# Two-layer mixture-of-experts block: the weights' split moved behind the first routing, 71 routed tiles, another ending

**Trace summary.** The page is one execution under the profiler, slowest core; times in us unless marked ns, Lnnn a source line. Parts: engine busy times, 40 slices in busy tenths (PEclk is TensorE's granted clock), DMA queues, the critical chain, the costliest instruction groups (busy, mean ns, idle before and its releaser), DMA issues.

```text
span 868.1 us, 12945 instructions
## 1 busy us (share of the span) xinstructions
PE 718.9 (83%) x4308; PEld 597.7 (69%) x4308; DVE 445.8 (51%) x1082; ACT 353.9 (41%) x925; POOL 442.2 (51%) x511
## 2 busy tenths in 40 slices
PE   3839979898988888967886688968988889889986
PEld 3628868776767777854664476857777767677875
DVE  7798714233333324346999938834332333333456
ACT  3516504333233333447874354713332333333452
POOL 6790233564646554448887350052655556565342
PEclk9978989999999999988999987998999999999997
DMA  9600000111111111031101010010111111111064
GB/s 319 223 0 2 14 24 26 41 38 36 43 34 43 34 40 37 26 105 41 49 14 37 25 37 1 2 37 16 43 37 43 34 40 41 36 44 34 25 183 124
DMA packets 45151, 44.04 MB, mean 51 GB/s; under 512 B 6048, under 2 KB 39840, under 8 KB 44704
## 3 DMA queue, kind: packets, MB, share of 16 engines
q1 hardware_dynamic: 35872, 24.32, 9.2%
q0 software_dynamic: 9216, 18.89, 7.9%
HBM read 27.46 MB, written 15.73 MB: 50 GB/s over the span
## 4 chain that ended last, share of the span: by engine, by line
PE 63%; DVE 17%; another core or an unknown queue 6%; ACT 6%; issue 5%; DMA 1%; POOL 1%; SPq 0%; DVEq 0%; ACTq 0%; POOLq 0%
PE psY L1388 14%; PE psH L1371 7%; PE psG L1239 5%; PE psH L1306 5%; PE psG L1237 5%; PE psG L1238 4%; PE psU L1239 4%; PE psU L1237 4%; PE psU L1238 4%; DVE hr L733 2%; PE psT L1350 2%; DVE rec L1012 2%; DVE hs L733 1%; DVE XN L723 1%
## 5 line engine op out<-in xcount | busy, mean ns | idle before, releaser
L614 POOL DMA_INDIRECT results<-yout,target x144 | 141.6, 983 | 186.2 <-DVE yout L929 144.3
L733 DVE TENSOR_TENSOR hr<-silu,psU 128x512 f32<-128x512 f32 x144 | 98.8, 686 | 260.8 <-ACT silu L1143 112.9
L599 POOL DMA_INDIRECT rows<-tokens,source x144 | 138.9, 965 | 151.3 <-DVE source L877 84.5
L1143 ACT ACTIVATE silu<-psG 128x512 f32<-128x512 f32 x144 | 86.2, 599 | 214.5 <-PE psG L1239 134.7
L1388 PE MATMUL psY<-W,hT 128*128 x1120 | 152.5, 279 | 22.9 <-issue 12.6
L1388 PEld LDWEIGHTS psY<-W,hT 128*128 128x128 f32 x1120 | 136.1, 192 | 33.7 <-issue 21.3
L1136 ACT ACTIVATE hT<-psH 128x512 f32<-128x512 f32 x144 | 85.9, 596 | 118.8 <-PE psH L1371 70.4
L1371 PE MATMUL psH<-ident,hr 128*128 128x128 f32 x576 | 88.1, 276 | 23.4 <-DVE hr L733 20.1
L1371 PEld LDWEIGHTS psH<-ident,hr 128*128 128x128 f32 x576 | 69.9, 141 | 50.5 <-DVE hr L733 30.3
L1237 PE MATMUL psG<-W13H,xTH 128*128 x144 | 69.8, 484 | 10.7 <-DVE xTL L905 10.7
L1306 PE MATMUL psH<-W2S,hs 128*128 128x128 f32 x512 | 67.9, 298 | 10.5 <-DVE hs L733 10.5
(11 more groups left out here) (177 smaller groups left out, 1288.7 us busy)
## 6 DMA issues: line engine op xcount, KB each, us to landing
W<-w_e SPq DMA_DIRECT2D x3, 2048.0 KB, 13.4
tokens<-XN SPq DMA_DIRECT2D x16, 256.0 KB, 3.6
Y<-results SPq DMA_DIRECT2D x32, 128.0 KB, 2.4
YF<-results SPq DMA_DIRECT2D x16, 256.0 KB, 5.0
rows<-tokens,source POOLq DMA_INDIRECT x144
results<-yout,target POOLq DMA_INDIRECT x144
X<-x SPq DMA_DIRECT2D x8, 256.0 KB, 5.5
out<-X SPq DMA_DIRECT2D x8, 256.0 KB, 3.2
```

Of the source, the lines that this page charges most:

```text
L599: pool.indirect_dma_start(rows[:, g % RING, t, :], None, tokens, bass.IndirectOffsetOnAxis(ap=source[:, tile:tile + 1], axis=0))\
L614: pool.indirect_dma_start(results, bass.IndirectOffsetOnAxis(ap=target[:, tile:tile + 1], axis=0), yout[:, g % 2, t, :], None).then_inc(y_ ...
L733: dve.tensor_tensor(hidden, silu[:, s.u % 2, :], psU[:, s.u % 2, :], ALU.mult).then_inc(h_done, 1)
L1143: act.activation(silu[:, s.u % 2, :], psG[:, s.u % 2, :], ACT.Silu).then_inc(silu_done, 1)
```

**Timings so far.**

| what | value |
|---|---|
| time, median of 3 runs | 873.38 us (872.22 to 873.67) |
| the profiled execution, its time and its span | 869.82 us, 868.1 us |
| busy share PE, DVE, ACT, POOL | 83%, 51%, 41%, 51% |
| 70 to 101 us (batches, layer 0): PE, DVE, POOL busy of 31.0 us | 30.61, 25.59, 0.00 us |
| 535 to 567 us (batches, layer 1): PE, DVE, POOL busy of 32.0 us | 31.24, 26.80, 0.00 us |
| 340 to 362 us (routed tiles, layer 0): PE busy of 22.0 us | 22.00 us |
| 827 to 868 us (the ending): PE, DVE, ACT, POOL busy of 41.0 us | 30.85, 24.87, 16.26, 12.42 us |
| mean of one x copy after the transposes (L903) | 691 ns |
| last product of the shared expert (L1306), start and length | 856.80 us, 6.53 us |
| the same product at 835.46 us | 3.74 us |

**Computes.**

```python
def ffn(h):                                   # h: [4096, 128], layer-normalised
    probs = softmax(h @ gate_W.T)             # 8 experts
    top_v, top_i = top_k(probs, 2)            # two experts for each token
    routed = sum over the 2 of top_v * (silu(h @ w1_e) * (h @ w3_e)) @ w2_e    # F = 512
    shared = sum over n of (silu(h @ w1_s[n]) * (h @ w3_s[n])) @ w2_s[n] / 8   # 8 x 64
    return 0.5 * shared + 0.5 * routed
x = x + 0.5 * ffn(layernorm(x))
x = x + attention(layernorm(x))               # cumulative sums, SwiGLU
x = x + 0.5 * ffn(layernorm(x))
```

**Change tried.** GpSimd starts the split only after VectorE's first batch comparison of layer 0. The rows of a layer's first group are transposed two places before the loop of routed tiles: TensorE does it ahead of the last product of the shared expert, VectorE copies them ahead of the last addition. 71 tiles are run, so the last group has 3. At the end GpSimd adds nothing any more: ScalarE scales chunks 0, 2 and 4, TensorE adds the two scaled parts of each by products with the identity into PSUM, VectorE adds the sum to X; VectorE takes five chunks (1, 3, 5, 6, 7) and starts one step earlier.

```diff
+RUN = TOPK * NT // P + E - 1
+LAST = RUN - GT * (GROUPS - 1)
-POOL_CHUNKS = (0, 2, 4, 6)
-DVE_CHUNKS = tuple(c for c in range(CHUNKS) if c not in POOL_CHUNKS)
-HALF_STEP = 25
+PE_CHUNKS = (0, 2, 4)
+DVE_CHUNKS = tuple(c for c in range(CHUNKS) if c not in PE_CHUNKS)
+HALF_STEP = 24
+SCALE_STEP = 25
+SUM_STEP = {28: 0, 30: 1, 32: 2}
+SUM_LAG = 1
...
                     pool.wait_ge(experts_in, 48)
+                    pool.wait_ge(tile_made, 1)
                     for j in range(2 * WPARTS):
...
-            link = Chain(pool, last_link_pool)
-            pool.wait_ge(sh_added, CHUNKS + FRONT[1])
-            for n, c in enumerate(POOL_CHUNKS):
...
-                link.then(pool.tensor_tensor(xs, xs, ys[:, 0, :, :], ALU.add))
...
                 for k in range(SHARED):
+                    if k == front[l] + 6 % FT:
+                        copy_xT(Step.of(0, 2 * GT))
                     if k == done[0]:
                         shared_steps(1)
...
-                pipelined(dve, [(gated_routed, 2), (copy_y, 4), (copy_xT, 0)], TILES_R, 2 * GT,
+                pipelined(dve, [(gated_routed, 2), (copy_y, 4), (copy_xT_later, 0)], RUN, 2 * GT,
                           straight=True)
...
+                    def add_sums(n):
+                        dve.wait_ge(last_summed, n + 1)
+                        chunk = slice(PE_CHUNKS[n] * CH, (PE_CHUNKS[n] + 1) * CH)
+                        xs = X[:, chunk, :].rearrange("p t d -> p (t d)")
+                        dve.tensor_tensor(xs, xs, last_y[n % 2][:, :], ALU.add).then_inc(last_added_sums, 1)
...
+                    if l == 1 and k >= SCALE_STEP:
+                        n, half = divmod(k - SCALE_STEP, TOPK)
+                        if n < len(PE_CHUNKS):
+                            act.wait_ge(yf_in[PE_CHUNKS[n]], 16 * TOPK)
+                            for t in range(PE_CHUNKS[n] * CH, (PE_CHUNKS[n] + 1) * CH):
+                                i = act.activation(YF[:, half, t, :], YF[:, half, t, :], ACT.Copy,
+                                                   scale=gates[:, half, t:t + 1])
...
                     if k < front[l]:
                         in_shared(Step.of(k, 2 * FT))
+                    if k == front[l] + 1:
+                        transpose_rows(Step.of(0, 2 * GT))
                     if 5 <= k < front[l] + 5:
                         out_shared(Step.of(k - 5, 2 * FT))
...
+                def sum_results(n):
+
+                    pe.wait_ge(last_scaled, TOPK * (n + 1))
...
+                    for k in range(TOPK):
+                        i = pe.matmul(last_y[n % 2][:, :], ident[:, :],
+                                      YF[:, k, chunk, :].rearrange("p t d -> p (t d)"),
+                                      start=(k == 0), stop=(k == TOPK - 1))
+                    i.then_inc(last_summed, 1)
```

More of the change, by code:

```diff
@@ L392, in macaron @@
         last_link = sem("last_link")
-        last_link_pool = sem("last_link_pool")
         last_scaled = sem("last_scaled")
         last_added = sem("last_added")
-        last_added_pool = sem("last_added_pool")
+        last_summed = sem("last_summed")
+        last_added_sums = sem("last_added_sums")
         routed_added = sem("routed_added")
@@ L439, in shared_at, with fetched, sent @@
         def shared_at(l, k):
-            return l * (SHARED + TILES_R) + (k if k < front[l] else TILES_R + k)
-        first_routed = [l * (SHARED + TILES_R) + front[l] for l in range(2)]
+            return l * (SHARED + RUN) + (k if k < front[l] else RUN + k)
+        first_routed = [l * (SHARED + RUN) + front[l] for l in range(2)]
+        def fetched(l, g):
+            whole = l * GROUPS // RING + g // RING + 1
+            short = (l if g % RING == (GROUPS - 1) % RING else 0) + (1 if g == GROUPS - 1 else 0)
+            return 16 * (GT * whole - (GT - LAST) * short)
+        def sent(l, par, groups):
+            whole = l * GROUPS // 2 + groups
+            short = 0 if par != (GROUPS - 1) % 2 else l + (1 if groups == GROUPS // 2 else 0)
+            return 16 * (GT * whole - (GT - LAST) * short)
         def wait_apart(eng, semaphore, value):
@@ L480, in _ @@
                 for p in range(2):
-                    sp.wait_ge(y_sent[p], 16 * TILES_R // 2 * (l + 1))
+                    sp.wait_ge(y_sent[p], sent(l, p, GROUPS // 2))
                 if l == 1:
@@ L487, in _ @@
                             sp.dma_start(YF[:, k, chunk, :], results_v[:, k, chunk, :]).then_inc(yf_in[c], 16)
-                    by_pool, by_dve = 0, 0
+                    by_pe, by_dve = 0, 0
                     for c in range(CHUNKS):
-                        if c in POOL_CHUNKS:
-                            by_pool += 1
-                            sp.wait_ge(last_added_pool, by_pool)
+                        if c in PE_CHUNKS:
+                            by_pe += 1
+                            sp.wait_ge(last_added_sums, by_pe)
                         else:
@@ L607, in send_result @@
                     if last and t == 0:
-                        pool.wait_ge(y_sent[g % 2], 16 * GT * (GROUPS // 2 * (l + 1) - 1))
-                    if last and t < GT - 1:
-                        pool.wait_ge(y_part, (GT - 1) * l + t + 1)
+                        pool.wait_ge(y_sent[g % 2], sent(l, g % 2, GROUPS // 2 - 1))
+                    if last and t < LAST - 1:
+                        pool.wait_ge(y_part, (LAST - 1) * l + t + 1)
                     elif last or t == 0:
@@ L619, in _ @@
                     for t in range(GT):
-                        if g < GROUPS:
+                        if g * GT + t < RUN:
                             fetch_row(g, t)
-                        if g >= SEND_LAG:
+                        if 0 <= (g - SEND_LAG) * GT + t < RUN:
                             send_result(g - SEND_LAG, t)
@@ L677, in _ @@
                               at={k: scale_ahead(chunks) for k, chunks in LN_STEPS.items() if k < POOL_END})
-            link = Chain(pool, last_link_pool)
-            pool.wait_ge(sh_added, CHUNKS + FRONT[1])
-            for n, c in enumerate(POOL_CHUNKS):
[L683 to L687, removed]
-                link.then(pool.tensor_tensor(xs, xs, ys[:, 0, :, :], ALU.add))
-                pool.wait_ge(last_scaled, TOPK * n + 2)
-                pool.tensor_tensor(xs, xs, ys[:, 1, :, :], ALU.add).then_inc(last_added_pool, 1)
         @block.vector
@@ L879, in _ @@
                 slots_of()
-                taken = 0
-                for k in range(SHARED):
-                    if k == done[0]:
-                        shared_steps(1)
-                    for _ in range(PLAN[l].get(k, 0)):
-                        batch(taken)
-                        taken += 1
-                    if k == TABLE_STEP[l]:
-                        table()
-                        experts()
-                def gated_routed(s):
-                    gated(hr[:, s.u % 2, :], s, s.i + first_routed[l])
                 def copy_xT(s):
@@ L907, in copy_xT, with gated_routed, copy_xT_later @@
                        .then_inc(xT_done, 1)
+                taken = 0
+                for k in range(SHARED):
+                    if k == front[l] + 6 % FT:
+                        copy_xT(Step.of(0, 2 * GT))
+                    if k == done[0]:
+                        shared_steps(1)
+                    for _ in range(PLAN[l].get(k, 0)):
+                        batch(taken)
+                        taken += 1
+                    if k == TABLE_STEP[l]:
+                        table()
+                        experts()
+                def gated_routed(s):
+                    gated(hr[:, s.u % 2, :], s, s.i + first_routed[l])
+                def copy_xT_later(s):
+                    if s.i > 0:
+                        copy_xT(s)
                 def copy_y_last(par, t):
-                    dve.wait_ge(y_psum, TILES_R * (l + 1) - GT + t + 1)
+                    dve.wait_ge(y_psum, RUN * (l + 1) - LAST + t + 1)
                     if t == 0:
-                        dve.wait_ge(y_sent[par], 16 * GT * (GROUPS // 2 * (l + 1) - 1))
+                        dve.wait_ge(y_sent[par], sent(l, par, GROUPS // 2 - 1))
                     return dve.tensor_copy(yout[:, par, t, :], last_y[t % 2][:, t * D:(t + 1) * D])
                 def copy_y(s):
-                    if isinstance(s.i, int) and TILES_R - GT <= s.i < TILES_R - 1:
-                        copy_y_last(s.u // GT, s.u % GT).then_inc(y_part, 1)
+                    if s.i >= RUN - LAST:
+                        copy_y_last(s.u // GT, s.u % GT).then_inc(y_done if s.i == RUN - 1 else y_part, 1)
+                        return
                     if s.u % GT != GT - 1:
@@ L922, in copy_y @@
                     g, par = s.over(GT), s.u // GT
[L923 to L926, removed]
+                    dve.wait_ge(y_psum, s.i + (RUN * l + 1))
                     if s.past(2 * GT):
-                        dve.wait_ge(y_sent[par], 16 * GT * (s.over(2 * GT) + l * GROUPS // 2))
```

(50 more changed lines are left out.)

**Effect.** New time over old: 1.0029, so close to no change.

The changed kernel took 870.26 us (median of 34 runs, 866.98 to 875.19), the kernel before, run beside it, 868.12 us (863.0 to 873.67): a ratio of 1.0029, 95% interval 1.0014 to 1.0043. It is slower by 0.3%; forecast was faster by 7 us (866 us against the 873.38 us of the three runs then on record). The profiled execution of the changed kernel took 874.71 us, near the upper end of its runs.

What follows compares the result with a forecast made beforehand. In layer 0 the routing was taken to bound, with VectorE and TensorE nearly full in the batches. Terms 5 - 6 - 3 - 2 = -6 us, perhaps -8, against 873.38 us; predicted 866 us, between 848 and 873.

Steps and rivals of the forecast that it cites:

- late split: Layer 0, split moved from routing to batches: 14.7 us gained, 20 lost, a net cost of about 5 us.
- The other parts of the change: Outside the split: one routed tile less 6 us, earlier first-row transposes 3 us, end of kernel 2 us, all gains.
- first rows: Start of routed tiles: transposes, copies and addition leave it; 2.3 us gained in layer 0, under 1 in layer 1.
- one tile fewer: Routed tiles: a tile costs 2.73 us of a full TensorE, and a scatter; 3 us gained per layer, 6 in all.
- The mechanism of the split: Layer 0: a VectorE operation that reads SBUF waits until the GpSimd instruction in flight ends; 2.00 us for one.
- The routing: Layer 0 before the batches: 33.7 us against layer 1's 19.0 without split; the change takes out the 14.7 us difference.
- The batches: Layer 0: about four of 16 pass in the split's 29 us, twelve need some 22 more; 51 us, not 31.
- the rival that the forecast called the strongest: Layer 0: all batch operations wait, TensorE's clock falls; split costs 15 us, ending brings nothing: 878 us. Slower overall: 0.10.
- reads SBUF: Layer 0: any VectorE operation reading SBUF was said to wait for the GpSimd instruction in flight.
- The ending: End of kernel: VectorE's additions stop waiting, TensorE gets three 1.9 us sums; last product starts perhaps 2 us earlier.
- the clock as a possible extra: End of kernel: last product perhaps at full clock, 3.74 us in place of 6.53; total -8 us, not -6.

**Why the prediction failed.**

The main cause of the slower time is the late split. Taken back alone, it brought the changed kernel from 870.90 to 861.39 us, 0.6% under the kernel before; put alone into the kernel before, it brought that from 867.55 to 879.03 us. So it costs 9.5 to 11.5 us, where the forecast had it at 5. The other parts of the change together are a gain, but of 6.2 us (861.39 against 867.55, both with the early split) to 8.1 us (870.90 against 879.03, both with the late one), where the forecast had them at 11. The forecast time of 866 us lies only 4 us off because it was counted from 873.38 us, 5.3 us above the 868.12 us that the kernel before takes in more runs; that nearness is luck.

The trace of the kernel before (span 868.1 us) and the second trace of the changed kernel (span 869.4 us), cut at the same events, give this sum in us. It is one execution each, so the smaller terms are no firmer than the spread that is told with them:

| stretch | before | changed | difference | forecast |
|---|---|---|---|---|
| start to the first instruction of layer 0's table (split) | 99.85 | 110.15 | +10.3 | +5 |
| table to the first routed tile, layer 0 (first rows) | 31.49 | 28.88 | -2.6 | -2.3 |
| first tile of layer 0 to the routing of layer 1 (one tile fewer) | 386.39 | 382.42 | -4.0 | -3 |
| routing of layer 1 to its table | 48.92 | 48.91 | 0.0 | 0 |
| table to the second tile, layer 1 (first rows) | 24.66 | 26.30 | +1.6 | -0.7 |
| second tile to the last copy of a result (one tile fewer) | 237.34 | 234.85 | -2.5 | -3 |
| last copy to the end (other ending) | 39.45 | 37.89 | -1.6 | -2 |
| sum | | | +1.3 | -6 |

- **The mechanism of the split was right; its size, +5 us in the sum, is the step that failed.** The forecast said that a VectorE operation that reads SBUF waits for the split instruction in flight, in the batches as in the routing, and put the net at +5 us: 14.7 us gained in the routing, 20 lost in the batches. In the traces the net is +10.3 us, and both terms were too kind.
- *The routing* got 12.8 us shorter, not 14.7. Without the split it still takes 20.8 to 21 us in layer 0, not the 19.0 of layer 1 that the forecast took over, since VectorE then waits twice for some 2 us, for ScalarE and for TensorE, and in layer 1 once.
- *The batches* got 23.1 us longer in the first trace (53.4 in place of 30.3), not 20. Of these, 20.9 come during the split: up to the fifth batch's products it takes 28.95 us (57.32 to 86.27) in place of 8.0 (69.54 to 77.55). The last 2.15 come after it: TensorE, idle for two thirds of the split's 28.9 us, came back at a granted clock of 0.50, its lower level of 1.2 GHz, with 0.63 us a product in place of 0.39, and its same 161 instructions up to the table took 24.45 us in place of 22.30. The fall of TensorE's clock stood only in the rival that the forecast called the strongest (878 us), not in its sum.
- **Why the batches are the worse place** shows in the counts. About as many VectorE instructions pass during the split in either place: 31 in 29.1 us in the routing of the kernel before, 30 in 28.9 us in the batches. But 25 of the 30 are of the two kinds that wait, and they are short: they make five batches, which take 8.0 us without the split. In the routing longer instructions pass, and products from PSUM and reductions stand between that do not wait, though the reductions read SBUF as well: one took 0.42 us at 38.58 us of the kernel before, in the middle of a subtraction (38.35 to 40.76 us), so the forecast's "reads SBUF" was too wide. What passes there would take about 16 us without the split (an estimate: 29.1 less the 12.8 gained). And TensorE, busy for 17.3 of 33.7 us in the routing, was busy for 30 of 30.35 us in the batches, and starves. The Trainium skill, "SBUF — State Buffer", section "SBUF: two separate sides", describes the port pair that VectorE and GpSimd share as an exclusive lock: a VectorE operation with two SBUF inputs (against a GpSimd operation that reads SBUF, as the split's do), or in a mode that takes both ports, or the GpSimd operation, whichever starts first, has it for the whole instruction. The trace agrees: the comparison of 0.45 us took 2.62 us under a subtraction of 2.36 us, while VectorE's products from PSUM kept their 0.68 us.
- **The first rows** were forecast at 3 us in all, of which 2.3 in layer 0. Layer 0 gave 2.6. Layer 1 was to give under 1 us and cost 1.6: with the early transposes GpSimd's first run of gathers there has 16 instructions, not 12, and VectorE and ScalarE go on only 2.5 to 3.2 us after the run. With a pause after the 12th gather, and nothing else changed, the changed kernel came to 0.9992 of the kernel before (0.9977 to 1.0008), from 1.0046 in one series and 1.0029 in the larger one: shortening this standstill is worth some 3 to 5 us, and the forecast had taken its 11 us for fixed.
- **One tile fewer** was forecast at 6 us and gave 6.5 in this pair of traces. No run changed it alone. The two stages took 386.4 and 384.6 us in layer 0 and 237.3 and 238.6 us in layer 1 in the two traces with 72 tiles, 379.1 to 382.4 and 232.0 to 238.7 us in the five with 71: the size fits, within a wide spread.
- **The ending** was forecast at 2 us by an earlier last product, with the clock as a possible extra. It gave 1.6 us the other way round: the three sums of 1.88 us hold TensorE up, and the last product starts 29.4 us after the last copy of a result in place of 28.2; but TensorE no longer idles, and the product takes 3.73 us in place of 6.53. With the late split alone and the old ending the product took 5.17 us and the stretch from the last copy to the end 38.06 us, and with the new ending that stretch took 37.8 to 38.5 us in five traces: the gain lies between nothing and 1.6 us.

With the terms as measured (+10.3 for the split, -1.0 for the rows, -6.5 for the tiles, -1.6 for the ending) the sum is +1.3 us in this pair, and the timed runs give +2.1 us (870.26 against 868.12). The gains in this pair, 9.1 us, are more than the 6.2 to 8.1 us of the timed runs, which are the firmer measure.

**What to carry to other kernels.**

Work that blocks another engine's operations does not get cheaper by leaving the stage that it visibly delays: price it in the new stage by how many blocked operations pass for each blocking instruction and how little time these take undisturbed, and add what the engine that is full there loses, its clock included. A stage without the disturber (here the second layer) bounds what the move can give back, but the other waits of the stage come up before that bound. And where two engines stand still together, look at what transfers run just then before calling the length fixed.

**What the runs showed of the hardware.**

- VectorE and ScalarE stood still together at the start of the routed tiles, and went on shortly after GpSimd's first run of gathers: 2.5 us after it with 12 gathers (11.3 us of standstill), 3.1 to 3.2 us after it with 16 (14.4 us), and 2.3 us after it when a pause cut the run to 12 (8.55 us). What the engines wait for is not in the trace, and stays open: the profile calls it another core or an unknown queue, and instruction loads are only a guess. Why the run ends after 12 gathers where the transposes come late, in layer 1, also stays open: the code lets the 13th wait for the first group's transposes, but in the kernel before these had ended at 579.5 us, and GpSimd went on at 586.81 us, 0.3 us after VectorE.
- The standstills inside the routed tiles belong to the single execution: 25.4 us on the chain in one trace of the changed kernel and 6.6 in another. The stage was only 3.8 us longer, so such pieces of the chain are not what the stage would save without them.
